# Spiking layer and mixture of experts: late groups in three rounded passes, gating on ScalarE, and three moves of small steps

## The chip, the core and the metric

One of the eight cores of a Trainium2 chip runs the whole program. Its engines are TensorE (PE, with its weight loads as PEld), VectorE (DVE), ScalarE (ACT), GpSimd (POOL) and SyncE (SP), which issues most DMAs. The metric is the device time of one launch in microseconds (us); the median of three runs stands for a kernel.

## The reference

The input is x (16 x 256 tokens of 256 channels, float32). Two layers are added to it, one after the other.

The first adds spikes: with rates = relu(x) / 1000, the potential is the running sum of the rates over the tokens plus a start value from `cond`, and a token gets 1 / 0.001 times the difference of the floors of two neighbouring potentials. Call the result x1.

The second is a mixture of experts on the 4096 tokens of x1:

```
shared = silu(x1 @ w1) * (x1 @ w3) @ w2                 # 256 -> 512 -> 256
s      = sigmoid(concat(x1, cond) @ router_W)           # 8 experts
top 2 of s + bias; gates = s of the two, divided by their sum
routed = sum over the two of gate * (gelu(x1 @ W1e[e]) @ W2e[e])
out    = x1 + (shared + routed) / 3
```

## The kernel before

The tokens are cut into eight groups of 512 (`GT`). PE multiplies in two ways. A float32 product is recorded as two instructions. A rounded product (`float32r`) is one, and accuracy is kept by three passes (`three`): every operand is split into a rounded high part and the rest, and high x high, low x high and high x low are added up in PSUM.

**Early groups 0 to 3** (`shared(g)`): for each of four blocks b of 128 hidden channels, `up(g, b)` makes two halves of 512 columns (w1 into one PSUM bank, w3 into another; six passes each), ACT takes silu of the first (`silu`), DVE multiplies (`hid`, line 1133), and `down(g, b)` adds the block's part of the output with float32 products into `ps_d`, four token tiles by 256 columns. The order on PE is up 0, up 1, up 2, down 0, up 3, down 1, down 2, down 3. `finish(g)` on DVE (line 1036) adds a third of `ps_d` to the rows. Between these steps, at places written out by hand, PE also turns the rows of later groups (`to_rows`, lines 1260 and 1261, copied to SBUF by `copy_rows` on ACT, line 570), and counts the places of the tokens per expert for one of four routes (`ranks(r)`, lines 1272 to 1274, which waits for DVE's `prefix`, line 869). DVE works through a stream of small steps (spikes, routing) by a budget of us written in `FILL` and `EXPERT_FILL`. ACT also splits each group's x1 (`split`, line 553, with `split_lo` on DVE, line 1010) and the weights (`split_w`, lines 539 and 540) as their DMAs land. POOL scatters rows into the experts' slots (`scatter`, line 434).

**Expert steps**: 36 steps of two tiles of 128 slots, as a pipeline. In step s PE transposes tile pair s (`to_channels`, line 1370, into bank `ps_x[s % 2]`), multiplies pair s - 1 with the first expert matrix, transposes the gelu of pair s - 2 (line 1411), and multiplies pair s - 3 with the second matrix. ACT and DVE make the high and low parts in between (lines 701, 1156, 710, 1172), and POOL scatters the outputs y to DRAM (`scatter_y`, line 449). Ranks of routes 2 and 3 stand at the end of steps 1 and 8. Step 1 waits for `finish(3)`, since its bank is one that `finish(3)` reads.

**Late groups 4 to 7** run the same `shared(g)`, with nothing beside it on PE. SP loads y back in units of 256 tokens (`load_y`, five buffers `yv`), and DVE's `unit(n)` does four `scalar_tensor_tensor` of 256 columns: y times its gate (one value per partition) plus the row, for two choices and two tiles (line 1054). `fill_late` says behind which block each of the 16 units stands; SP stores each finished unit, and the next load into its buffer waits for it. Group 7's last two units of output wait for `finish(7)`, which ends the program but for their stores.

Each engine runs its own instructions in the order written; semaphores order the engines against each other. So an instruction that waits holds back all that is behind it on its engine.

Of the kernel before, what the change touches and what calls it, by code (L numbers as in the profile page):

```python
# [4 lines left out]
P = 128  # L5
# [7 lines left out]
def build_spiking_moe(nc, x_t, cond_t, router_w, router_b, w_all, out, x_slots, y_rows):  # L13
    F32 = mybir.dt.float32
# [48 lines left out]
    with ctx:  # L63
# [90 lines left out]

        rates = [front[:, 0, c, :] for c in range(CC)]
# [19 lines left out]
        ps_x, ps_h = [ps[0], ps_d[0]], [ps[2], ps_d[1]]  # L175
# [46 lines left out]
        s_up = sem("up_done")  # L222
        s_act = sem("silu_made")
        s_hid = sem("hidden_made")
        s_wdown = sem("w_down_loaded")
        s_down = sem("down_done")
# [13 lines left out]
        s_yv = [sem(f"y_loaded{n}") for n in range(YR)]  # L240
        s_cmid = sem("first_choice_added")
# [4 lines left out]
        CONSTS, GATE_STEPS = 21, 12  # L246

# [145 lines left out]
        def _(pool):  # L393
# [119 lines left out]
            for k in range(NCHUNK):  # L513
                pool.wait_ge(s_wlo[k], 16)

        @block.scalar
        def _(act_e):
# [59 lines left out]
            def silu(g, b):  # L577
                act_e.wait_ge(s_up, g * SB + b + 1)
# [8 lines left out]
            def beside(g, at):  # L587
# [23 lines left out]
                elif g == 1:  # L611
# [11 lines left out]
                    elif at == 6:  # L623
                        copy_rows(2, 1)
                    elif at == 7:
                        split(2)
                        copy_rows(3, 0)
# [37 lines left out]
            def shared(g):  # L665

                for b in range(SB):
# [4 lines left out]
                    if g < NS:  # L672
                        beside(g, 2 * b + 1)
                    elif b == SB - 1 and g + 1 < NG:
                        split(g + 1)
# [20 lines left out]
            def experts():  # L696
                for s in range(STEPS + 3):
                    if s < STEPS:
                        act_e.wait_ge(s_ext, s + 1)
                        after(act_e, s_eup, s - 1)  # L700
                        nc.scalar.activation(xt_hi[s % 2].rearrange("p c s -> p (c s)"), ps_x[s % 2][:, :],  # L701
# [10 lines left out]
                    if 3 <= s:  # L712
# [4 lines left out]
                        nc.scalar.activation(y_sb[(s - 3) % YB], down_bank[s - 3][:, :], ACT.Copy).then_inc(s_ey, 1)  # L717
                    if s == STEPS + 2:
                        silu(NS, 0)
# [24 lines left out]
        def _(dve):  # L744
# [736 lines left out]
```

## Time and profile before

| | us |
|---|---|
| median of three runs | 338.25 (337.38 to 339.94) |
| profiled execution | 337.02 |
| its span, first to last instruction | 334.9 |
| mean granted clock of TensorE | 0.99 of full |
| busy: PE / PEld / DVE / ACT / POOL | 306.2 / 277.5 / 218.1 / 172.7 / 156.5 |

Times in the trace count from the start of the span. In the chain of waits PE has 70% of the span, DVE 12%. The early groups run to about 104 us, the expert steps to about 259, the late groups to the end. A busy PE is not PE at its peak, since matmuls are pipelined; how much a stage costs is better read from the starts of like instructions.

### The profile page before, as it was taken

The numbers are of one execution on the slowest core, as the hardware profiler recorded it, in microseconds if no ns is written. First come the engines' busy times: TensorE is split into PE (matmuls) and PEld (weight loads), VectorE is DVE, ScalarE is ACT, GpSimd is POOL, SyncE is SP. The second block draws the span as 40 slices with busy tenths as digits, with TensorE's granted clock in tenths as the row PEclk, the third lists the DMA queues.
The fourth block names the chain that finished last, engine by engine and source line by source line (L and its number), as shares of the span: only waits on it lengthen the run. The fifth ranks groups of instructions, "written<-read, shape, count | busy, mean of one in ns | idle before, by whom it ended". The sixth has DMA issues, their size and how long they took to land.

```text
span 334.9 us, 6758 instructions
## 1 busy us (share of the span) xinstructions
PE 306.2 (91%) x1948; PEld 277.5 (83%) x1948; DVE 218.1 (65%) x512; ACT 172.7 (52%) x303; POOL 156.5 (47%) x180
## 2 busy tenths in 40 slices
PE   0599999989998799879999899999999989999995
PEld 0488888868886699879999899999999868888884
DVE  4888879789878998459744344544431197866662
ACT  5759863973667475835555465756555211212020
POOL 3401115878864047546777777777777200000000
PEclk9999999997999999979999999999999999999999
DMA  6899665467996335433676565555322489847011
GB/s 188 166 360 205 170 140 162 134 203 162 307 185 206 98 95 143 146 112 120 169 221 208 181 216 176 171 177 173 135 104 110 135 297 339 284 154 219 2 63 63
DMA packets 36353, 57.79 MB, mean 173 GB/s; under 512 B 7520, under 2 KB 22880, under 8 KB 36320
## 3 DMA queue, kind: packets, MB, share of 16 engines
q1 hardware_dynamic: 27056, 30.03, 30.4%
q0 software_dynamic: 9264, 27.34, 27.3%
q8 instruction: 18, 0.29, 0.4%
q14 instruction: 15, 0.12, 0.1%
HBM read 33.15 MB, written 24.20 MB: 171 GB/s over the span
## 4 chain that ended last, share of the span: by engine, by line
PE 70%; DVE 12%; issue 6%; DMA 5%; POOL 3%; ACT 3%; SPq 1%; DVEq 0%; POOLq 0%; ACTq 0%
PE ps_d L1244 14%; PE ps L1217 12%; PE ps L1219 12%; PE ps L1218 12%; POOL x_slots L434 2%; PE ps L1411 2%; PE ps_d L1411 2%; PE ps L1370 2%; PE ps_t L1217 1%; DVE front L777 1%; PE ps_d L1370 1%; PE ps_r L1219 1%; DVE x L783 1%; PE ps_t L1219 1%; PE ps_r L1217 1%
## 5 line engine op out<-in xcount | busy, mean ns | idle before, releaser
L434 POOL DMA_INDIRECT x_slots<-base,slot_i x64 | 68.0, 1063 | 40.8 <-issue 22.8
L1217 PE MATMUL ps<-w_hi,parts 128*128 x192 | 58.7, 306 | 3.7 <-DVE parts L1156 1.3
L1244 PE MATMUL ps_d<-w_down,works 128*128 128x256 f32 x240 | 56.3, 386 | 1.6 <-DVE works L1133 1.6
L1219 PE MATMUL ps<-w_lo,parts 128*128 x192 | 54.7, 285 | 0.0
L1218 PE MATMUL ps<-w_hi,parts 128*128 x192 | 54.4, 283 | 0.0
L1217 PE MATMUL ps<-x_hi,w_hi 128*128 128x512 f32 x128 | 54.0, 422 | 0.0
L1244 PEld LDWEIGHTS ps_d<-w_down,works 128*128 128x128 f32 x240 | 46.3, 195 | 8.8 <-DVE works L1133 2.0
L580 ACT ACTIVATE works<-ps 128x512 f32<-128x512 f32 x32 | 19.0, 594 | 65.9 <-PE ps L1219 64.2
L1219 PE MATMUL ps<-x_lo,w_hi 128*128 128x512 f32 x128 | 51.2, 400 | 0.0
L1218 PE MATMUL ps<-x_hi,w_lo 128*128 128x512 f32 x128 | 51.0, 398 | 0.0
L449 POOL DMA_INDIRECT y_rows<-front,y_row x40 | 39.2, 981 | 12.2 <-issue 10.4
L1217 PEld LDWEIGHTS ps<-w_hi,parts 128*128 128x128 f32 x192 | 36.8, 192 | 4.6 <-issue 4.6
L449 POOL DMA_INDIRECT y_rows<-works,y_row x32 | 31.5, 985 | 14.8 <-issue 7.9
L1218 PEld LDWEIGHTS ps<-w_hi,parts 128*128 128x128 f32 x192 | 36.9, 192 | 0.0
L1219 PEld LDWEIGHTS ps<-w_lo,parts 128*128 128x128 f32 x192 | 36.7, 191 | 0.0
L1133 DVE TENSOR_TENSOR works<-works,ps 128x512 f32<-128x512 f32 x30 | 20.5, 685 | 20.8 <-ACT works L580 20.7
L1219 PEld LDWEIGHTS ps<-x_lo,w_hi 128*128 128x128 f32 x128 | 24.3, 190 | 5.8
L1218 PEld LDWEIGHTS ps<-x_hi,w_lo 128*128 128x128 f32 x128 | 24.6, 192 | 5.2
L1217 PEld LDWEIGHTS ps<-x_hi,w_hi 128*128 128x128 f32 x128 | 24.5, 191 | 5.2
L1156 DVE TENSOR_TENSOR parts<-ps_d,parts 128x512 fp32r<-128x512 f32 x18 | 12.4, 686 | 18.6 <-ACT parts L701 18.6
L402 POOL DMA_DIRECT2D w_lo<-w_all x9 | 8.7, 966 | 32.0 <-ACT w_lo L540 31.9
L706 ACT ACTIVATE works<-ps 128x512 f32<-128x512 f32 x24 | 14.4, 599 | 17.1 <-PE ps L1219 17.1
(156 smaller groups left out, 645.8 us busy)
## 6 DMA issues: line engine op xcount, KB each, us to landing
xg<-x_slots SPq DMA_DIRECT2D x72, 129.0 KB
w_lo<-w_all POOLq DMA_DIRECT2D x9, 512.0 KB, 6.5
front<-y_rows SPq DMA_DIRECT2D x9, 512.0 KB, 5.5
x<-x_t SPq DMA_DIRECT2D x16, 256.0 KB, 5.1
xg<-w_all POOLq DMA_DIRECT2D x8, 512.0 KB, 7.7
out<-base SPq DMA_DIRECT2D x16, 256.0 KB, 2.8
xg<-y_rows SPq DMA_DIRECT2D x7, 512.0 KB, 4.7
x_slots<-zeros SPq DMA_DIRECT2D x1, 1024.0 KB, 8.7
```

Source lines behind the costliest of these rows:

```text
L434: nc.gpsimd.indirect_dma_start(x_slots, bass.IndirectOffsetOnAxis(ap=slot_i[:, k, r * RT + t:r * RT + t + 1], axis=0), base[:, rows_at(g) ...
L449: nc.gpsimd.indirect_dma_start(y_rows, bass.IndirectOffsetOnAxis(ap=y_row[:, 2 * s + u:2 * s + u + 1], axis=0), y_sb[s % YB][:, u * C:(u + ...
L580: nc.scalar.activation(act[:, b % 2, :], ps[2 * (b % 2)][:, :], ACT.Silu).then_inc(s_act, 1)
L706: nc.scalar.activation(gelu[:, (s - 1) % 2, :], up_bank[s - 1][:, :], ACT.Gelu).then_inc(s_ege, 1)
L1133: nc.vector.tensor_tensor(hid_of(g, b), act[:, b % 2, :], ps[2 * (b % 2) + 1][:, :], ALU.mult).then_inc(s_hid, 1)
L1156: nc.vector.tensor_tensor(xt_lo[s % 2].rearrange("p c s -> p (c s)"), ps_x[s % 2][:, :], xt_hi[s % 2].rearrange("p c s -> p (c s)").bitcas ...
L1217: nc.tensor.matmul(out, x_hi, w_hi, start=start, stop=False, skip_group_check=True)
L1218: nc.tensor.matmul(out, x_lo, w_hi, start=False, stop=False, skip_group_check=True)
L1219: return nc.tensor.matmul(out, x_hi, w_lo, start=False, stop=stop, skip_group_check=True)
L1244: last = nc.tensor.matmul(ps_d[t // 2][:, (t % 2) * C:(t % 2 + 1) * C], hid_of(g, b)[:, t * P:(t + 1) * P], w_down[:, b * C:(b + 1) * C], ...
L1370: last = nc.tensor.transpose(ps_x[s % 2][:, c * 2 * P + u * P:c * 2 * P + (u + 1) * P], xg[:, s % XR, u, c * P:(c + 1) * P], ident)
L1411: last = nc.tensor.transpose(ps_h[s % 2][:, m * 2 * P + u * P:m * 2 * P + (u + 1) * P], gelu[:, s % 2, u * C + m * P:u * C + (m + 1) * P], ...
```

## The change

- `ranks(1)` moves from between the halves of `up(2, 3)` to behind it, `ranks(2)` from step 1 to step 2 of the experts, `ranks(3)` from the end of step 8 into step 9. The second rows of group 2 are made one `down` later, and their copy on ACT behind `split(2)`.
- Step 1's transposes go to bank `ps[3]`; the wait for `finish(3)` moves to step 3.
- silu waits for the first half of `up` alone (`s_gup`), and DVE's hid for both.
- Late groups, 15 of 16 blocks: ACT rounds the hidden block (`hid_hi`), POOL subtracts (`hid_lo`), and `down` takes three rounded passes against `wd_hi` and `wd_lo`, which ACT and DVE make once in the last expert steps. Only the last block of group 7 stays float32.
- `up(g+1, 0)` moves ahead of `down(g, 3)` in the late groups.
- ACT multiplies y with the gate in place (`gate_y`, 64 of 128 x 256), four to six behind each block from block 3 of group 4 on (`GATED_AT`); `unit` becomes two plain additions of 512 columns, and the units move to later blocks (`UNITS_AT`), the last three behind block 3 of group 7.

```diff
+        wd_hi, wd_lo = [parts[:, 2 * n:2 * n + 2, :].rearrange("p n s -> p (n s)") for n in (0, 1)]
+        hid_hi, hid_lo = parts[:, 4:6, :], parts[:, 6:8, :]
...
-        ps_x, ps_h = [ps[0], ps_d[0]], [ps[2], ps_d[1]]
+        ps_x = [ps[0], ps[3]] + [ps[0], ps_d[0]] * (STEPS // 2 - 1)
+        ps_h = [ps[2], ps_d[1]]
...
+        GATED_AT = {(NS, 3): 5, (NS + 1, 0): 5, (NS + 1, 1): 4, (NS + 1, 2): 6, (NS + 1, 3): 5,
+                    (NS + 2, 0): 5, (NS + 2, 1): 4, (NS + 2, 2): 6, (NS + 2, 3): 5, (NS + 3, 0): 5,
+                    (NS + 3, 1): 4, (NS + 3, 2): 6, (NS + 3, 3): 4}
+        UNITS_AT = {(NS + 1, 0): (0,), (NS + 1, 1): (1,), (NS + 1, 2): (2,), (NS + 1, 3): (3,),
+                    (NS + 2, 0): (4, 5), (NS + 2, 1): (6,), (NS + 2, 2): (7,), (NS + 2, 3): (8,),
+                    (NS + 3, 0): (9, 10), (NS + 3, 1): (11,), (NS + 3, 2): (12,), (NS + 3, 3): (13, 14, 15)}
...
+            for g in range(NS, NG):
+                for b in range(SB - (g == NG - 1)):
+                    pool.wait_ge(s_hhi, (g - NS) * SB + b + 1)
+                    nc.gpsimd.tensor_tensor(hid_lo[:, b % 2, :], hid_of(g, b), hid_hi[:, b % 2, :].bitcast(F32),
+                                            ALU.subtract).then_inc(s_hlo, 1)
...
-                act_e.wait_ge(s_up, g * SB + b + 1)
+                act_e.wait_ge(s_gup, g * SB + b + 1)
...
-                    elif at == 6:
-                        copy_rows(2, 1)
                     elif at == 7:
                         split(2)
+                        copy_rows(2, 1)
...
-                    elif b == SB - 1 and g + 1 < NG:
-                        split(g + 1)
+                    else:
+                        if b == SB - 1 and g + 1 < NG:
+                            split(g + 1)
+                        if (g, b) != (NG - 1, SB - 1):
+                            hid_rounded(g, b)
+                        gated = sum(v for at, v in GATED_AT.items() if at < (g, b))
+                        for i in range(gated, gated + GATED_AT.get((g, b), 0)):
+                            gate_y(i)
+
+            def gate_y(i):
+
+                n, k, t = i // 4, i // 2 % 2, i % 2
+                u = UNIT_AT[n]
+                act_e.wait_ge(s_gate, GATE_STEPS)
+                act_e.wait_ge(s_yv[n % YR], 16 * (n // YR + 1))
+                row = yv[n % YR][:, 2 * t + k, :]
+                nc.scalar.activation(row, row, ACT.Copy, scale=gate[:, k, 2 * u + t:2 * u + t + 1]
+                                     ).then_inc(s_ygate, 1)
+
+            def hid_rounded(g, b):
+
+                act_e.wait_ge(s_hid, g * SB + b + 1)
+                if g == NS and b < 2:
+                    act_e.wait_ge(s_edn, STEPS)
+                else:
+                    act_e.wait_ge(s_down, g * SB + b - 1)
+                nc.scalar.activation(hid_hi[:, b % 2, :], hid_of(g, b), ACT.Copy).then_inc(s_hhi, 1)
 
             def experts_beside(s):
...
+                    if s == STEPS:
+                        act_e.wait_ge(s_eup, STEPS)
+                        act_e.wait_ge(s_wdown, 16)
+                        nc.scalar.activation(wd_hi, w_down[:, :], ACT.Copy).then_inc(s_wdhi, 1)
...
-                par, seen, at = n % YR, n // YR + 1, home_of(u // 2) + 2 * (u % 2)
...
-                dve.wait_ge(s_gate, GATE_STEPS)
-                dve.wait_ge(s_yv[par], 16 * seen)
-                for k in range(2):
-                    if k == 1:
-                        dve.wait_ge(s_cmid, n + 1)
-                    for t in range(2):
-                        tile = base[:, at + t, E:E + C]
-                        last = nc.vector.scalar_tensor_tensor(tile, yv[par][:, 2 * t + k, :],
-                                                              gate[:, k, 2 * u + t:2 * u + t + 1], tile,
-                                                              ALU.mult, ALU.add)
-                    last.then_inc(s_cmid if k == 0 else s_comb, 1)
+                dve.wait_ge(s_ygate, 4 * (n + 1))
+                tile = base[:, at:at + 2, E:E + C]
+                chosen_y = yv[par].rearrange("p (t k) c -> p t k c", t=2)
+                nc.vector.tensor_tensor(tile, chosen_y[:, :, 0, :], tile, ALU.add).then_inc(s_cmid, 1)
+                dve.wait_ge(s_cmid, n + 1)
...
+                    dve.wait_ge(s_up, g * SB + b + 1)
...
-                n = {(4, 3): 0, (4, 4): 1, (4, 5): 2, (4, 7): 3, (5, 1): 4, (5, 3): 5, (5, 4): 6, (5, 5): 7,
-                     (5, 7): 8, (6, 1): 9, (6, 3): 10, (6, 5): 11, (6, 7): 12, (7, 1): 13, (7, 3): 14,
-                     (7, 5): 15}.get((g, at))
-                if n is not None:
-                    unit(n)
+                if at % 2 == 1:
+                    for n in UNITS_AT.get((g, at // 2), ()):
+                        unit(n)
...
+            dve.wait_ge(s_wdhi, 1)
+            nc.vector.tensor_tensor(wd_lo, w_down[:, :], wd_hi.bitcast(F32), ALU.subtract).then_inc(s_wdlo, 1)
...
+                    last.then_inc(s_gup if half == 0 else s_up, 1)
...
+                rounded = g >= NS and (g, b) != (NG - 1, SB - 1)
+                if rounded:
+                    pe.wait_ge(s_hlo, (g - NS) * SB + b + 1)
+                    pe.wait_ge(s_wdlo, 1)
                 for t in range(TT):
-                    last = nc.tensor.matmul(ps_d[t // 2][:, (t % 2) * C:(t % 2 + 1) * C], hid_of(g, b)[:, t * P:(t + 1) * P],
-                                            w_down[:, b * C:(b + 1) * C], start=b == 0 and t % 2 == 0,
-                                            stop=b == SB - 1, skip_group_check=True)
+                    dst = ps_d[t // 2][:, (t % 2) * C:(t % 2 + 1) * C]
+                    first, toks, cols = b == 0 and t % 2 == 0, slice(t * P, (t + 1) * P), slice(b * C, (b + 1) * C)
+                    if not rounded:
+                        last = nc.tensor.matmul(dst, hid[:, b, toks], w_down[:, cols], start=first,
+                                                stop=b == SB - 1, skip_group_check=True)
+                    else:
+                        last = three(dst, hid_hi[:, b % 2, toks], hid_lo[:, b % 2, toks], wd_hi[:, cols],
+                                     wd_lo[:, cols], first, b == SB - 1)
                 last.then_inc(s_down, 1)
...
-                if g != NS:
+                if g < NS:
                     up(g, 0)
...
-                if g == 2:
-                    up(2, 3, (0,))
-                    ranks(1)
-                    up(2, 3, (1,))
-                else:
-                    up(g, 3)
+                up(g, 3)
                 if g == 0:
                     to_rows(1, 0)
-                elif g == 1:
-                    to_rows(2, 1)
+                elif g == 2:
+                    ranks(1)
                 elif g == 3:
                     to_rows(5, 1)
                 down(g, 1)
                 if g == 0:
                     to_rows(1, 1)
+                elif g == 1:
+                    to_rows(2, 1)
                 down(g, 2)
                 if g == 1:
                     to_rows(3, 0)
+                elif NS <= g < NG - 1:
+                    pe.wait_ge(s_xlo, g + 2)
+                    up(g + 1, 0)
                 down(g, 3)
...
-                if s == 1:
+                if s == 2:
                     ranks(2)
...
-                elif s == 8:
-                    ranks(3)
...
-                    if s == 1:
+                    if s == 3:
                         pe.wait_ge(s_base, 2 * NS)
...
+                    elif s == 9:
+                        ranks(3)
...
```

## Rows read from the trace of the kernel before

**Rows 1.** waits of PE: engine, tile, line, for whom: us in total, times, longest.

```profile
PE ps_r L1272 <- DVE prefix L869: 4.0, 3, 2.1
...
PE ps_d L1244 <- DVE works L1133: 1.6, 1, 1.6
```

**Rows 2.** windows of 8 us: busy per engine (instructions), PEclk, DMA share, GB/s.

```profile
74.00:82.00 8.00, 8.00 (x33) 6.70 (x33) 6.65 (x27) 1.54 (x2) 6.78 (x9) 0.79 0.56 119
...
146.00:154.00 8.00, 8.00 (x58) 8.00 (x58) 4.13 (x16) 3.02 (x6) 2.33 (x3) 0.79 0.38 111
...
268.00:276.00 8.00, 6.36 (x29) 5.19 (x28) 7.72 (x16) 1.54 (x2) 0.00 (x0) 1.00 0.88 294
```

**Rows 3.** chain of waits, late groups: start us, us, engine, tile, line, instructions.

```profile
289.50 5.18 PE ps_d L1244 x24
...
307.56 5.18 PE ps_d L1244 x24
```

**Rows 4.** timeline of PE, last expert step: start us, us, engine, line, operation.

```profile
256.43 0.28 PE L1217 MATMUL ps_r<-w_hi,parts 128*128 x1
...
257.86 0.40 PE L1217 MATMUL ps<-x_hi,w_hi 128*128 128x512 f32 x1
```

**Rows 5.** timeline of PE around the ranks; idle before it and releaser in brackets.

```profile
73.61 0.43 PE L1272 MATMUL ps_r<-member,earlier 128*128 128x64 f32 x2 [1.34 <-DVE prefix L869]
...
74.31 0.48 PE L1217 MATMUL ps<-x_hi,w_hi 128*128 128x512 f32 x1
...
82.44 0.58 PE L1217 MATMUL ps<-x_hi,w_hi 128*128 128x512 f32 x1
...
89.13 0.39 PE L1260 MATMUL ps_t<-mix,x 128*128 128x136 f32 x2
...
89.97 0.48 PE L1217 MATMUL ps<-x_hi,w_hi 128*128 128x512 f32 x1
...
145.80 0.43 PE L1272 MATMUL ps_r<-member,earlier 128*128 128x64 f32 x2 [2.13 <-DVE prefix L869]
...
151.81 0.60 PE L1370 MATMUL ps<-mix,xg 128*128 128x128 f32 x4
...
153.66 0.60 PE L1411 MATMUL ps<-mix,works 128*128 128x128 f32 x4
```

**Rows 6.** timeline of POOL, where it starts again.

```profile
152.25 1.01 POOL L449 DMA_INDIRECT y_rows<-works,y_row  x1 [5.37 <-PE ps L1219]
```

**Rows 7.** timeline of ACT in group 3.

```profile
84.79 1.06 ACT L539 ACTIVATE w_hi<-xg 128x1024 fp32r<-128x1024 f32 x1 [0.61 <-DMA xg<-w_all]
...
87.18 0.39 ACT L570 ACTIVATE base<-ps_t 128x272 f32<-128x272 f32 x1
```

**Rows 8.** timeline of DVE, expert step 1.

```profile
108.71 0.66 DVE L1156 TENSOR_TENSOR parts<-ps_d,parts 128x512 fp32r<-128x512 f32 x1
```

**Rows 9.** groups by line and form, ACT: busy us, mean ns, idle before.

```profile
L532 ACT ACTIVATE front<-front,cond 128x257 int32<-128x257 f32 x32 | 14.3, 501 | 6.5 <-issue 5.9 <-DVE front L759 0.6
...
L570 ACT ACTIVATE base<-ps_r 128x272 f32<-128x272 f32 x16 | 6.4, 397 | 0.8 <-PE ps_r L1261 0.3
...
L553 ACT ACTIVATE x_hi<-x 128x1024 fp32r<-128x1024 f32 x7 | 7.3, 1050 | 0.0
```

**Rows 10.** timeline of ACT, four activations with a pointer bias.

```profile
119.22 1.70 ACT L532 ACTIVATE front<-front,cond 128x257 int32<-128x257 f32 x4
```

**Rows 11.** timeline of all engines, the end of group 7.

```profile
325.66 0.60 ACT L580 ACTIVATE works<-ps 128x512 f32<-128x512 f32 x1 [3.91 <-PE ps L1219]
...
326.29 0.69 DVE L1133 TENSOR_TENSOR works<-works,ps 128x512 f32<-128x512 f32 x1 [2.11 <-ACT works L580]
...
330.84 1.29 DVE L1036 SCALAR_TENSOR_TENSOR base<-ps_d,base 128x512 f32<-128x512 f32 x2 [3.87 <-PE ps_d L1244]
```

**Rows 12.** groups by line and form, DVE.

```profile
L1010 DVE TENSOR_TENSOR x_lo<-x,x_hi 128x1024 fp32r<-128x1024 f32 x7 | 8.5, 1221 | 2.2 <-ACT x_hi L553 2.2
```

**Rows 13.** groups by line and form, POOL.

```profile
L479 POOL TENSOR_SCALAR_AFFINE_SELECT mix<-mix 128x128 f32<-128x128 f32 x1 | 0.3, 294 | 0.0
```

More of the change, by code:

```diff
@@ L222, in build_spiking_moe @@
         s_up = sem("up_done")
+        s_gup = sem("gate_half_up_done")
         s_act = sem("silu_made")
         s_hid = sem("hidden_made")
+        s_hhi = sem("hidden_hi_made")
+        s_hlo = sem("hidden_lo_made")
         s_wdown = sem("w_down_loaded")
+        s_wdhi = sem("w_down_hi_made")
+        s_wdlo = sem("w_down_lo_made")
         s_down = sem("down_done")
@@ L240, in build_spiking_moe @@
         s_yv = [sem(f"y_loaded{n}") for n in range(YR)]
+        s_ygate = sem("y_gated")
         s_cmid = sem("first_choice_added")
@@ L700, in experts @@
                         after(act_e, s_eup, s - 1)
-                        nc.scalar.activation(xt_hi[s % 2].rearrange("p c s -> p (c s)"), ps_x[s % 2][:, :],
+                        nc.scalar.activation(xt_hi[s % 2].rearrange("p c s -> p (c s)"), ps_x[s][:, :],
                                              ACT.Copy).then_inc(s_exhi, 1)
@@ L1041, in unit @@
                 u = UNIT_AT[n]
-                par, seen, at = n % YR, n // YR + 1, home_of(u // 2) + 2 * (u % 2)
+                par, at = n % YR, home_of(u // 2) + 2 * (u % 2)
                 if u // 2 < NG - 1:
@@ L1046, in unit @@
                     dve.wait_ge(s_scat[u // 4], 16 * 2 * RT)
-                dve.wait_ge(s_gate, GATE_STEPS)
-                dve.wait_ge(s_yv[par], 16 * seen)
-                for k in range(2):
-                    if k == 1:
-                        dve.wait_ge(s_cmid, n + 1)
-                    for t in range(2):
-                        tile = base[:, at + t, E:E + C]
-                        last = nc.vector.scalar_tensor_tensor(tile, yv[par][:, 2 * t + k, :],
-                                                              gate[:, k, 2 * u + t:2 * u + t + 1], tile,
-                                                              ALU.mult, ALU.add)
-                    last.then_inc(s_cmid if k == 0 else s_comb, 1)
+                dve.wait_ge(s_ygate, 4 * (n + 1))
[3 more added lines that the diff above has]
+                dve.wait_ge(s_cmid, n + 1)
+                nc.vector.tensor_tensor(tile, chosen_y[:, :, 1, :], tile, ALU.add).then_inc(s_comb, 1)
             def stream():
@@ L1155, in experts @@
                         after(dve, s_eup, s - 1)
-                        nc.vector.tensor_tensor(xt_lo[s % 2].rearrange("p c s -> p (c s)"), ps_x[s % 2][:, :],
+                        nc.vector.tensor_tensor(xt_lo[s % 2].rearrange("p c s -> p (c s)"), ps_x[s][:, :],
                                                 xt_hi[s % 2].rearrange("p c s -> p (c s)").bitcast(F32),
@@ L1234, in up @@
                                      c == 0, c == CC - 1)
-                if 1 in halves:
-                    last.then_inc(s_up, 1)
+                    last.then_inc(s_gup if half == 0 else s_up, 1)
             def down(g, b):
@@ L1369, in to_channels @@
                     for c in range(CC):
-                        last = nc.tensor.transpose(ps_x[s % 2][:, c * 2 * P + u * P:c * 2 * P + (u + 1) * P],
+                        last = nc.tensor.transpose(ps_x[s][:, c * 2 * P + u * P:c * 2 * P + (u + 1) * P],
                                                    xg[:, s % XR, u, c * P:(c + 1) * P], ident)
```

## The prediction

> **What bounds the kernel now.** I read the waits of TensorE (PE) first. After the start little is lost: three waits at `ranks` (4.0 us together) and one at the first late group's last `down` (1.6 us) are the largest [rows 1]. Then the clock by stretches: twice a wait at `ranks` was followed by a fall to the lower level (1.2 GHz). Over 8 us the mean granted clock was 0.79, so each fall cost 8 x 0.21 = 1.7 us of PE work; after the 1.6 us wait near 274 the clock stayed at 1.00 [rows 2]. Last the chain of waits in the late groups: group 5's last three `down` blocks start at 289.50 and group 6's at 307.56, a period of 18.06 us, all of it PE [rows 3]. So a late group is PE's, and whatever takes PE's place there sets the end.
>
> **One down block.** Three float32 blocks take 5.18, one 1.73 us [rows 3]. Twelve rounded 256-column products run from 256.43 to 257.86, 1.43 us, weight loads included [rows 4]; a three-pass block is also twelve such products. It saves 0.30, and 15 blocks save 4.5 us of PE. One `up` block takes (18.06 - 4 x 1.73) / 4 = 2.79.
>
> **Ranks of route 3.** PE now waits 2.13 us until 145.80 and then pays a fall of 1.7 [rows 2, 5]. In step 9, behind transposes and products (151.81 to 153.66 in the step after, 1.85 us [rows 5]), the wait shrinks to 0.3 and the fall has no cause: **-3.5 us**. Late next could be the scatter of route 3; but POOL restarts at 152.25, after 5.37 us idle, on PE's step 9 [rows 6] and moves along.
>
> **Ranks of route 1.** PE idles 1.34 us until 73.61, then comes the other fall; group 3 starts at 82.44 [rows 2, 5]. Behind the whole `up` block it becomes 72.27 + 1.40 + 0.70 (ranks, to 74.31) + 5.18 = 79.5, 2.9 earlier. Half is given back: the second rows of group 4 (89.13, 0.84 long) need the copy of the first, which ScalarE (ACT) makes from 87.18 on, behind silu and the weight split that starts at 84.79 as a weight DMA lands [rows 5, 7]. PE gets there at 79.5 + 2.79 + 0.84 + 2.79 = 85.9, waits 1.7 and goes on at 87.6: **-1.5 us**, if that DMA lands when it did (POOL issues it behind scatters that don't move).
>
> **Edits at nothing.** Step 1's transposes in another bank lose a wait, but their products need VectorE's (DVE) `xt_lo` of 108.71 to 109.37 [rows 8]; the same covers ranks of route 2, the remaining 0.5 of the 4.0. Rows of group 2 later: a `down` on either side covers the copy; at worst the 0.9 they take. The earlier silu helps DVE before group 3, and the wait at 85.9 takes it back. `wd_hi` and `wd_lo` (1.05 and 1.22 by their shape [rows 9, 12]) lie in the last expert steps, where ACT and DVE have gaps; uncovered they would push the first late `down` by 2.3.
>
> **Late groups.** The queues decide here. ACT runs, per block, silu, `hid_hi` (which waits for DVE's hid) and four to six gates; `split(g+1)` stands behind silu of block 3, and `up(g+1, 0)`, now ahead of `down(g, 3)`, needs it. DVE runs `finish(g-1)` ahead of hid of block 0. So behind `down(g-1, 3)` the work is one line from engine to engine. A gate is 128x256 with a pointer scale. Its nearest row is 128x257 with a pointer bias: 0.50 long, four in 1.70, one every 0.40 [rows 9, 10]. A copy of 128x272 without a pointer takes 0.40, one every 0.30 with the same overlap [rows 9]: the lower bound. No overlap, 0.50, is the upper. I take 0.40. A hand-over between engines is 0.03 [rows 11]; 512-column work is 0.60 on ACT (0.50 to the next) and 0.69 on DVE [rows 11]:
>
> finish 1.2, hid 0.69, so 1.9 us after `down(g-1, 3)`. `hid_hi` 0.50, five gates: 4.4. silu, hid, `hid_hi`, four gates: 7.9. silu, hid, `hid_hi`, six gates: 12.2. silu 0.50, split 1.05, `x_lo` 1.22: **15.1** [rows 9, 11, 12]. PE's own work up to `up(g+1, 0)` is 3 x 2.79 + 3 x 1.43 = **12.6**. PE waits 2.5 us in groups 5 and 6, and their period is 16.9 + 2.5 = 19.4 instead of 18.06.
>
> In group 7 hid of block 3 ends at 13.6; behind it DVE has units 13 to 15 (six adds of 0.69, 4.0) and finish 1.3: 18.9. The last half of `up(4, 0)` starts at 257.86 and ends at 259.3 [rows 4]; 259.3 + 16.9 + 2 x 19.4 + 18.9 = 333.9, where the last finish now ends at 332.1 [rows 11]: **+1.8 us**. The 4.5 saved, and the 1.6 us wait of group 4, go to the line through ACT and a longer tail.
>
> POOL's subtract has no row. A one-input 128x128 select takes 0.29 [rows 13]; four times that is 1.2, with two inputs 2.4, the upper end; DVE's 0.69 for the shape is the lower. I take 1.2. The tightest user is `down(g, 2)`: `hid_hi` is ready at 9.9, PE comes at 11.2. At 2.4 that block starts 1.1 late, inside the 2.5 us wait: nothing at either end.
>
> Two rules bear on it. The Trainium skill ("GPSIMD Engine Reference", 3.1 Elementwise) measures 4497 ns for a 2048-element add; scaled to 512 that is an estimate of 1.1 us, and the sum stays. The Trainium skill ("SBUF — State Buffer", Who interferes with whom) says that a DVE instruction with two SBUF inputs and a POOL instruction that reads SBUF block each other; no run here shows it, and the sum would be 1.6 higher.
>
> **The sum.** 337.0 (own time; span 334.9) - 3.5 - 1.5 + 1.8 = 333.8 with no fall of the clock. Three waits are new: 1.7 in group 3, 2.5 twice. Of the waits of 1.3, 1.6 and 2.1 us above, two were followed by a fall. I count one fall of 1.7: 335.5. The runs' median lies 1.2 above this execution; I say **335.8**.
>
> **Rivals.**
> *Short gates (0.25).* One every 0.30: the line is 1.5 shorter per group, PE waits 1.0 and the tail shrinks as much: late groups 4.5 better, 333.8 - 4.5 = 329.3. For it: the lower bound is a row. Against: the row with a pointer is nearer.
> *Slower (0.15).* Gates don't overlap, because each has two waits ahead of it: 0.50. Place: the fifteen gates on ACT between hid 0 and split. Price 1.5 per group, 4.5 over three, and the 2.5 us waits become 4.0 with a fall after each: 333.8 + 4.5 + 3.4 = 341.7. It decides from about 0.48 per gate with no fall, from 0.40 if all three waits are followed by one.
> *The shared port (0.1).* DVE's adds (two inputs in SBUF) and POOL's subtract take turns. Where two units stand behind one hid (blocks (6, 0) and (7, 0)) the next hid comes 0.8 late: 333.8 + 1.6 = 335.4, with one fall 337.1. It is what the Trainium skill ("SBUF — State Buffer") states, as named above. For it: both work at that time. Against: hid itself reads PSUM.
> *Early moves worth less (0.05).* The weight DMA lands as late as PE gains: 337.
>
> **Chances.** The forecast has 0.45, from 333.8 (no fall) to 338.9 (three); nearly half of it lies below 334.9, which is 1% under the median, about what a measurement tells from no change. Faster: 0.2 + 0.25 = 0.45. Same: 0.25 + 0.1 + 0.03 = 0.38. Slower: 0.17. The range 329 to 341 takes in the short gates and most of the slower case; the forecast's own is 333.8 to 338.9.
>
> **What would show it.** In the changed profile: a wait of PE for `x_lo` of about 2.5 us ahead of `up(6, 0)` and `up(7, 0)`; gates every 0.40; down blocks of 1.43; no wait at `ranks` of routes 1 and 3; the last finish behind units 13 to 15, not behind PE. I am wrong if the late period is 16.9 (gates hidden), if `ranks` still stalls, or if `down` waits for POOL's subtract.

## The result and the profile after

| | us |
|---|---|
| changed kernel, median of 4 runs | 340.98 (340.54 to 342.05) |
| kernel before, beside it, 4 runs | 337.81 (336.11 to 339.94) |
| ratio, 95% interval | 1.013 (1.009 to 1.017) |
| profiled execution of the changed kernel | 340.54, span 338.8 |

The forecast was 335.8, a little faster. The kernel became 1.3% slower, so the direction was wrong. Ratios and their intervals, here and below, leave out the few executions that fell into a slower state, so they are not the plain quotients of the medians. The two profiled spans differ by 338.8 - 334.9 = 3.9 us. The first view is the timeline of PE in the changed kernel (start us, us, engine, line, operation; in brackets the idle time before and its releaser), at the rows that answer to [rows 4, 5].

```profile
73.91 0.33 PE L1325 MATMUL ps_r<-member,earlier 128*128 128x64 f32 x2
...
79.57 0.59 PE L1262 MATMUL ps<-x_hi,w_hi 128*128 128x512 f32 x1
...
91.07 0.47 PE L1313 MATMUL ps_t<-mix,x 128*128 128x136 f32 x2 [4.65 <-ACT base L591]
...
108.00 1.04 PE L1423 MATMUL ps<-mix,xg 128*128 128x128 f32 x8
...
258.32 0.40 PE L1262 MATMUL ps<-x_hi,w_hi 128*128 128x512 f32 x1
```

In the kernel before, the transposes of expert step 0 start here (timeline of PE):

```profile
104.38 0.60 PE L1370 MATMUL ps<-mix,xg 128*128 128x128 f32 x4
```

The 3.9 us are then: up to step 0, 108.00 - 104.38 = +3.6; from step 0 to the last half of `up(4, 0)`, 150.3 against 257.86 - 104.38 = 153.5 [rows 4], -3.2; from there to the end of the last finish, 77.2 against 74.3 [rows 4, 11], +2.9; the last stores behind it, +0.5.

**Group 3.** `ranks` of route 1 no longer stalls, and group 3 starts at 79.57, as forecast (79.5). Then PE waits 4.65 us, not 1.7, for ACT's copy of group 4's rows. The timelines of ACT, POOL and SP in the changed kernel show what the copy stands behind:

```profile
88.15 1.06 ACT L560 ACTIVATE w_hi<-xg 128x1024 fp32r<-128x1024 f32 x1 [4.20 <-DMA xg<-w_all]
...
90.54 0.39 ACT L591 ACTIVATE base<-ps_t 128x272 f32<-128x272 f32 x1
```

```profile
53.99 1.94 POOL L450 DMA_INDIRECT x_slots<-base,slot_i  x1 [4.81 <-issue]
...
79.20 0.97 POOL L413 DMA_DIRECT2D xg<-w_all  x1
...
79.32 0.80 SPq L296 DMA_DIRECT2D x<-x_t  x2
```

The weights of chunk 8 are split at 88.15, where they were split at 84.79 [rows 7]. POOL issues their load at 79.20. The kernel before issued it at 77.78 and had it 7.0 us later; here it takes 9.0. Right beside it, 0.1 us behind, SP issues two loads of x (group 7's); in the kernel before they came 1.9 us behind (its timelines of POOL and SP):

```profile
77.78 0.98 POOL L397 DMA_DIRECT2D xg<-w_all  x1
...
79.65 1.09 SPq L280 DMA_DIRECT2D x<-x_t  x2
```

The windows of 8 us (columns as in [rows 2]) show the fall of the clock behind the long wait, and none where `ranks` of route 3 stood:

```profile
92.00:100.00 8.00, 8.00 (x35) 6.79 (x35) 7.62 (x22) 4.92 (x9) 6.19 (x6) 0.80 0.83 163
...
144.00:152.00 8.00, 7.71 (x66) 7.50 (x66) 6.91 (x25) 4.36 (x9) 4.40 (x5) 1.00 0.35 127
```

**Late groups.** The timeline of PE of the changed kernel has two waits in each of groups 5 and 6. The first is ahead of `down(g, 2)`, which waits for POOL's subtract (the releaser is shown as "issue"); the second is for `x_lo` ahead of `up(g+1, 0)`:

```profile
288.59 0.36 PE L1262 MATMUL ps_d<-parts 128*128 128x256 f32 x1 [0.62 <-issue]
...
291.83 0.50 PE L1262 MATMUL ps<-x_hi,w_hi 128*128 128x512 f32 x1 [1.58 <-DVE x_lo L1059]
...
308.60 0.36 PE L1262 MATMUL ps_d<-parts 128*128 128x256 f32 x1 [1.08 <-issue]
...
311.85 0.50 PE L1262 MATMUL ps<-x_hi,w_hi 128*128 128x512 f32 x1 [1.59 <-DVE x_lo L1059]
```

That is 2.2 and 2.7 us a group (forecast 2.5), and the period is 311.85 - 291.83 = 20.0 us (forecast 19.4). That is 3.1 above PE's own 16.9; the two waits, as recorded, make up 2.7 of it. The timelines of ACT, DVE and POOL in group 6 and at the end show the parts:

```profile
298.26 0.63 ACT L720 ACTIVATE parts<-works 128x512 fp32r<-128x512 f32 x1 [4.14 <-DVE works L1178]
...
306.62 2.49 ACT L710 ACTIVATE front<-front,gate 128x256 f32<-128x256 f32 x6
```

```profile
299.47 1.79 DVE L1099 TENSOR_TENSOR base<-xg,base 128x512 f32<-128x512 f32 x1
301.29 0.69 DVE L1101 TENSOR_TENSOR base<-xg,base 128x512 f32<-128x512 f32 x1
301.90 0.68 DVE L1178 TENSOR_TENSOR works<-works,ps 128x512 f32<-128x512 f32 x1
...
334.23 1.28 DVE L1085 SCALAR_TENSOR_TENSOR base<-ps_d,base 128x512 f32<-128x512 f32 x2
```

```profile
298.97 1.74 POOL L534 TENSOR_TENSOR parts<-works,parts 128x512 fp32r<-128x512 f32 x1 [6.04 <-ACT parts L720]
```

Six gates take 2.49, one every 0.40, the value taken from [rows 9, 10]. A down block takes 1.42 (`down(5, 3)` runs from 294.72 to 296.14), as forecast (1.43). ACT idles 4.14 us ahead of `hid_hi` of block 0, with gates behind it. One of DVE's adds takes 1.79 instead of 0.69. It starts 0.50 us after POOL's subtract (298.97 to 300.71) and ends 0.55 us behind the subtract's end; the three other long adds of this kernel end 0.53 to 0.55 us behind the end of a subtract too.

### The profile page after: what moved, and what is told of

Read it like the earlier page. It is cut to its first block, busy times and chain, and to the rows that moved or that the text cites. A ratio compares the mean times of both kernels' runs of the same rounds, so it can differ in the third digit from the quotient of the medians.

```text
span 338.8 us, 7048 instructions
## 1 busy us (share of the span) xinstructions
PE 300.8 (89%) x2008; PEld 274.7 (81%) x2008; DVE 217.5 (64%) x481; ACT 207.4 (61%) x383; POOL 182.3 (54%) x195
## 4 chain that ended last, share of the span: by engine, by line
PE 52%; issue 10%; DVE 9%; ACT 9%; POOL 6%; DMA 5%; ACTq 1%; SPq 0%; DVEq 0%; POOLq 0%
PE ps L1262 10%; PE ps L1264 9%; PE ps L1263 9%; POOL x_slots L450 5%; PE ps_d L1295 4%; ACT front L710 3%; DMA xg<-w_all 3%; PE ps L1464 2%; DVE works L1178 2%; PE ps L1423 2%; PE ps_d L1464 2%; PE ps_r L1264 1%; PE ps_t L1264 1%; PE ps_r L1262 1%; PE ps_t L1262 1%
## 5 line engine op out<-in xcount | busy, mean ns | idle before, releaser
L450 POOL DMA_INDIRECT x_slots<-base,slot_i x64 | 68.8, 1075 | 42.8 <-issue 21.9
L1262 PE MATMUL ps<-w_hi,parts 128*128 x192 | 58.1, 303 | 5.4 <-DVE parts L1199 3.0
L1262 PE MATMUL ps<-x_hi,w_hi 128*128 128x512 f32 x128 | 53.2, 415 | 3.7 <-DVE x_lo L1059 3.2
L1263 PE MATMUL ps<-w_hi,parts 128*128 x192 | 53.8, 280 | 0.0
L534 POOL TENSOR_TENSOR parts<-works,parts 128x512 fp32r<-128x512 f32 x13 | 21.8, 1679 | 40.5 <-ACT parts L720 40.5
L1262 PEld LDWEIGHTS ps<-w_hi,parts 128*128 128x128 f32 x192 | 36.2, 188 | 6.6 <-issue 6.6
L465 POOL DMA_INDIRECT y_rows<-works,y_row x32 | 32.2, 1007 | 11.8 <-issue 7.9
L1263 PEld LDWEIGHTS ps<-w_hi,parts 128*128 128x128 f32 x192 | 36.3, 189 | 0.0
L1262 PEld LDWEIGHTS ps<-x_hi,w_hi 128*128 128x128 f32 x128 | 24.8, 194 | 9.4 <-DVE x_lo L1059 3.6
L1295 PE MATMUL ps_d<-w_down,works 128*128 128x256 f32 x136 | 31.5, 380 | 0.1
L1263 PEld LDWEIGHTS ps<-x_hi,w_lo 128*128 128x128 f32 x128 | 24.8, 194 | 4.9
L1295 PEld LDWEIGHTS ps_d<-w_down,works 128*128 128x128 f32 x136 | 25.3, 190 | 3.6 <-DVE works L1178 0.3
L751 ACT ACTIVATE works<-ps 128x512 f32<-128x512 f32 x24 | 14.4, 599 | 16.7 <-PE ps L1264 16.7
L1313 PE MATMUL ps_t<-mix,x 128*128 128x136 f32 x32 | 7.1, 304 | 18.1 <-DVE x L832 13.1
```

Of the source, the lines that this page charges most:

```text
L450: nc.gpsimd.indirect_dma_start(x_slots, bass.IndirectOffsetOnAxis(ap=slot_i[:, k, r * RT + t:r * RT + t + 1], axis=0), base[:, rows_at(g) ...
L465: nc.gpsimd.indirect_dma_start(y_rows, bass.IndirectOffsetOnAxis(ap=y_row[:, 2 * s + u:2 * s + u + 1], axis=0), y_sb[s % YB][:, u * C:(u + ...
L534: nc.gpsimd.tensor_tensor(hid_lo[:, b % 2, :], hid_of(g, b), hid_hi[:, b % 2, :].bitcast(F32), ALU.subtract).then_inc(s_hlo, 1)
L751: nc.scalar.activation(gelu[:, (s - 1) % 2, :], up_bank[s - 1][:, :], ACT.Gelu).then_inc(s_ege, 1)
L1262: nc.tensor.matmul(out, x_hi, w_hi, start=start, stop=False, skip_group_check=True)
L1263: nc.tensor.matmul(out, x_lo, w_hi, start=False, stop=False, skip_group_check=True)
```

## The experiments

**The late groups alone.** All early moves are undone, so the early part and the experts are those of the kernel before.

```diff
-  ranks(1) behind up(2, 3); ranks(2) in step 2; ranks(3) in step 9; ps_x[1] = ps[3]
+  ranks(1), (2), (3), rows of group 2, step 1's bank and wait: as before
-                act_e.wait_ge(s_gup, g * SB + b + 1)
+                act_e.wait_ge(s_gup if g >= NS else s_up, g * SB + b + 1)
```

> The late groups of the changed kernel alone: ranks of routes 1 to 3, step 1, the rows of group 2 and the start of silu in the early groups stand as before. Theory A (the late change loses by itself, the line over ScalarE and VectorE): group 4 starts near 258 as before, the late part takes 80.5 us as in the changed kernel and not 77.0, and the time is about 3.5 above the kernel before, 341. Rival F (the late change is about even and the early moves lose): the late part takes 77 us, and the time is that of the kernel before.

Measured: 340.89 against 336.87, ratio 1.011 (1.007 to 1.015). From the last half of `up(4, 0)` (258.70) to the end of the span (338.8) it takes 80.1 us, against 80.5 in the changed kernel and 77.0 before. The late change loses 3 to 4 us by itself; rival F is out.

**Gates and units spread.** The same work on ACT and DVE, in other places.

```diff
-  GATED_AT, behind hid_hi of blocks 0, 1, 2, 3 of a late group: 5, 4, 6, 5
+  GATED_AT: 7 ahead of hid_hi of block 0; 4, 2, 7 behind blocks 1, 2, 3
-  UNITS_AT: two units behind block 0 of groups 6 and 7, three behind the last block
+  UNITS_AT: one behind most blocks, two behind (5, 3), (6, 3), (7, 2) and (7, 3)
```

> The changed kernel with the gates of a late group moved on ScalarE: 7 ahead of the rounding of block 0's hidden values (where ScalarE waits 4.1 us), 4, 2 and 7 behind those of blocks 1, 2 and 3, and the units of VectorE spread so that two and not three stand ahead of the last finish. Theory D (the line over ScalarE and VectorE sets the period): up(6, 0) and up(7, 0) no longer wait for x_lo, the period falls from 20.0 to 16.9 us, the last finish comes about 15.7 instead of 19.3 us behind down(6, 3), and the time is about 331. Rival E (the subtract on POOL and the port it shares with VectorE set it): the waits stay above 1.5 us a group, and the time is about 338.

Measured: 332.55 against 337.50, ratio 0.983 (0.979 to 0.987): 8.4 below the changed kernel. The stretch from `up(4, 0)` to the end of the span is 71.4 us (260.51 to 331.9). Two windows of PE, ACT and DVE, first of this kernel, then of the changed one (columns as in [rows 2]):

```profile
280.00:296.00 16.00, 16.00 (x94) 14.08 (x93) 13.24 (x17) 12.56 (x27) 6.30 (x4) 1.00 0.59 167
296.00:312.00 16.00, 16.00 (x92) 13.95 (x91) 13.92 (x17) 12.66 (x28) 6.31 (x4) 1.00 0.72 241
```

```profile
280.00:296.00 16.00, 13.80 (x82) 11.93 (x81) 8.28 (x11) 12.13 (x27) 6.44 (x4) 1.00 0.53 165
296.00:312.00 16.00, 13.33 (x76) 11.38 (x75) 11.56 (x16) 11.75 (x26) 6.05 (x4) 1.00 0.72 230
```

PE is never idle, and `down(g, 3)` starts at 294.19 and 311.05 in groups 5 and 6:

```profile
294.19 0.28 PE L1267 MATMUL ps_d<-parts 128*128 128x256 f32 x1
...
311.05 0.28 PE L1267 MATMUL ps_d<-parts 128*128 128x256 f32 x1
```

The period is 16.86, PE's own 16.9. So rival E is out: POOL's subtracts are still there, and nine of DVE's adds still take 1.19 to 1.79, two of them here (timeline of DVE):

```profile
291.02 1.79 DVE L1104 TENSOR_TENSOR base<-front,base 128x512 f32<-128x512 f32 x1
...
300.77 1.67 DVE L1106 TENSOR_TENSOR base<-xg,base 128x512 f32<-128x512 f32 x1
```

The order of the gates and units was the limit. Gates on ACT and units on DVE moved together here; what each is worth alone was not tried.

**The subtract on DVE.**

```diff
-  pool.wait_ge(s_hhi, ...); nc.gpsimd.tensor_tensor(hid_lo, hid, hid_hi, subtract)
+  dve.wait_ge(s_hhi, ...);  nc.vector.tensor_tensor(hid_lo, hid, hid_hi, subtract)   # ahead of the units
```

> The changed kernel with the subtract that makes hid_lo on VectorE, ahead of the units, and not on POOL. Theory M (VectorE's adds with two inputs in SBUF wait while POOL subtracts): none of the adds of the units takes more than 0.75 us, where seven or more of the first ones take 1.8 now; VectorE gets 0.69 a block in exchange, so the time stays within 2 us of 341. Rival N (the long adds come from transfers that write SBUF at that time): adds of 1.8 us remain.

Measured: 344.57 against 336.11, ratio 1.026 (1.021 to 1.031). Groups of DVE by line and form in the late part (count, busy us, mean ns, idle before), first of this kernel, then of the changed one:

```profile
L1094 DVE TENSOR_TENSOR base<-front,base 128x512 f32<-128x512 f32 x9 | 6.2, 685 | 0.0
```

```profile
L1099 DVE TENSOR_TENSOR base<-front,base 128x512 f32<-128x512 f32 x9 | 8.4, 929 | 0.0
```

All 32 adds take 0.68 or 0.69; in the changed kernel four take 1.78 or 1.79 (the expectation's "seven or more" was a miscount). So the long adds come from POOL's subtract, and N is out. The time missed the expected band of 2 us around 341. DVE now waits for `hid_hi` ahead of its units (9.1 us idle in all), and PE waits for `x_lo` 2.4 and 2.6 us, but the late part of the profiled execution takes 80.7 us, about the 80.5 of the changed kernel. That execution (342.51) lies 2.0 above the changed kernel's by what stands ahead of the experts: step 0 starts at 109.67 and not at 108.00. Why the other three executions took 344.3 to 345.7, at a mean granted clock of 0.978 or 0.979, no trace shows.

**ranks of route 1 and rows of group 2, each put back in the changed kernel.**

```diff
-                up(g, 3)                      # ranks(1) behind it for g == 2
+                up(2, 3, (0,)); ranks(1); up(2, 3, (1,))
```

> The changed kernel with ranks of route 1 back between the halves of up(2, 3); everything else stays. Theory A (that move alone turned PE's 2.9 us into a wait for ScalarE's weight split in group 3): the 4.65 us wait at the rows of group 4 goes, the old 1.3 us wait at ranks comes back, expert step 0 starts near 104.4 instead of 108.0, and the time is about 337.4. Rival B (the rows of group 2, made later, hold back POOL's scatters and the weight transfers behind them, whatever ranks do): the weights still land near 88, PE still waits about 2 us at the rows of group 4, and the time is about 339.5.

Measured: 341.47 (ratio 1.011, 1.006 to 1.015). The split of chunk 8 stays at 88.14, and PE waits 3.39 us there besides 0.94 at `ranks`. A fails: with `ranks` back the weights are still late. B foresaw that, but its 339.5 was too low. (Another cause can make them late as well; the last rows of the table below tell.)

```diff
-                        split(2); copy_rows(2, 1)          # at 7
+                        copy_rows(2, 1)                    # at 6; to_rows(2, 1) behind up(1, 3)
```

> The changed kernel with the second rows of group 2 and their copy back where they were. Theory A: no change but for 0.5 us, about 341, and the weight split in group 3 still starts near 88. Rival B: POOL issues the weights 1.3 us earlier, the split starts near 85, the 4.65 us wait shrinks to about 1.5, and the time is about 337.5.

Measured: 341.53 (1.011, 1.006 to 1.015). Chunk 8 is issued at 78.67 and split at 87.17, 1.0 us earlier than in the changed kernel; PE waits 3.87. The time doesn't gain, so the rows are not the cause by themselves.

**The copies ahead of the weight splits.**

```diff
-  ACT: split_w(8); silu(3, 0); copy_rows(4, 0); silu(3, 1); copy_rows(4, 1); split_w(9)
+  ACT: silu(3, 0); copy_rows(4, 0); silu(3, 1); copy_rows(4, 1); split_w(8); silu(3, 2); split_w(9)
```

> The changed kernel with ScalarE's copies of group 4's rows ahead of the two weight splits (8 and 9) that stand behind them now. Theory A: PE's 4.65 us wait in group 3 goes, and with it the fall of the clock behind it (1.7 us); step 0 starts near 102 and the time falls by up to 6, to about 335. Rival C (the experts can't start earlier, since routing on VectorE or the tiles' transfers end last): step 1 still starts near 108, PE waits there instead, and the time is 339 to 341.

Measured: 336.41 against 337.50, ratio 0.997 (0.993 to 1.001), 4.6 below the changed kernel. The wait of 4.65 is gone, and the granted clock is 1.00 from 86 to 100. Timeline of PE, then a window of 8 us behind that wait (columns as in [rows 2]):

```profile
103.95 1.19 PE L1423 MATMUL ps<-mix,xg 128*128 128x128 f32 x8 [2.73 <-DMA xg<-x_slots]
```

```profile
104.00:112.00 8.00, 6.95 (x34) 6.21 (x35) 6.29 (x18) 4.60 (x7) 1.48 (x2) 0.57 0.46 153
```

Step 0 starts at 103.95 and not at 102: of the gain, 2.7 us turn into a wait for the first tiles, as rival C had it in part. And the fall of the clock does not go in this execution, as A said; it moves behind that wait, where 8 us at a mean clock of 0.57 cost 3.4 us of PE work.

**Where the weights' delay comes from.** Three kernels: silu of the early groups as before; group 7's x held back; both.

```diff
-                act_e.wait_ge(s_gup, g * SB + b + 1)
+                act_e.wait_ge(s_gup if g >= NS else s_up, g * SB + b + 1)
```

> The changed kernel with silu of the early groups waiting for the whole up block again. Theory H (the earlier silu shifts VectorE's work onto POOL's scatters, which then issue the weights of chunk 8 later): POOL issues them at 77.8 as before instead of 79.2, they are split near 85, PE's wait in group 3 shrinks by 2 to 3 us, and the time is about 338. Rival (POOL's issue is late for another reason): the split stays near 88, about 341.

```diff
+                if g == NG - 1:
+                    sp.wait_ge(s_w[NCHUNK - 2], 16)
                 sp.dma_start(x1k[n][:, c, :], x_t[c, :, bass.ds(g * GT, GT)])
```

> The changed kernel with the two loads of group 7's x held back until chunk 8 of the weights has landed. Theory J (the weights are late because these loads, which start at the same time, share the DMA engines with them): chunk 8 lands about 7.0 us behind its issue instead of 9.0, the split starts near 86, PE's wait in group 3 shrinks by 2 us, and the time is about 339. Rival K (the scatters ahead in POOL's queue hold the weights): the landing stays at 9 us, and the time is about 341.

> The changed kernel with silu of the early groups as before and the loads of group 7's x held back until chunk 8 has landed. Theory A (POOL's issue and the shared transfer together make the weights late): chunk 8 is issued at 78 and lands within 7.5 us, PE's wait at the rows of group 4 is 1.7 to 2.2 us instead of 4.65, and the time is about 338. Rival (something else, such as the scatters ahead in POOL's queue, holds the weights): the wait stays above 3 us, and the time is 340.

And the kernel before with `ranks(1)` alone behind `up(2, 3)`:

> The kernel before with ranks of route 1 alone moved behind up(2, 3). Theory A (PE and VectorE come 2 to 3 us earlier, so the loads of group 7's x start closer to the weights and share the DMA engines with them): chunk 8 is issued at 78 and lands 8 us or more later, PE waits 2.5 to 3.5 us at the rows of group 4, a fall of the clock follows, and the time is 0 to 1 us above the kernel before. The forecast's term (the weights land when they did): a wait of 1.7 us and a time 1.5 below the kernel before.

| kernel | load issued | split starts | between | PE's wait | ratio to before |
|---|---|---|---|---|---|
| before | 77.78 | 84.79 | 7.0 | none | 1 |
| changed | 79.20 | 88.15 | 9.0 | 4.65 | 1.013 |
| silu as before | 78.14 | 86.95 | 8.8 | 3.24 | 1.009 (1.004 to 1.013) |
| x held back | 78.96 | 86.85 | 7.9 | 3.59 | 1.011 (1.007 to 1.014) |
| both | 78.04 | 86.20 | 8.2 | 2.57 | 1.004 (0.999 to 1.008) |
| before, ranks(1) moved | 78.06 | 87.02 | 9.0 | 3.38 | 1.005 (1.001 to 1.009) |

Each line is one profiled execution. The kernels with the spread gates and with the subtract on DVE are the changed kernel up to here; they issued the load at 78.53 and 78.98, had it 9.8 us later, and PE waited 5.50 and 5.54. So differences of less than 1 us between the lines say little. Rows behind two of them: timelines of POOL and PE with silu as before, then of PE with `ranks(1)` alone moved:

```profile
53.38 1.03 POOL L450 DMA_INDIRECT x_slots<-base,slot_i  x1 [4.82 <-issue]
...
89.87 0.79 PE L1313 MATMUL ps_t<-mix,x 128*128 128x136 f32 x2 [3.24 <-ACT base L591]
```

```profile
89.93 0.53 PE L1260 MATMUL ps_t<-mix,x 128*128 128x136 f32 x2 [3.38 <-ACT base L570]
```

With the late silu the first scatter takes 1.03 us and not 1.94 (so in all eight traces of either kind), and POOL issues the weights 1.1 us earlier. Of that, only 0.5 is the silu's: from the first scatter to the issue it is 24.8 us with the late silu and in the kernel before, 25.2 with the early one; the rest is that the scatters themselves began at 53.38 and not at 53.99, and their begin differs by 0.7 us between kernels that are alike up to there. So theory H holds, at a smaller size than the 2 to 3 us of the wait that it named. Holding the x loads back takes 0.6 to 1.1 us off the transfer: J in part. Over all traces with a landing, the transfer takes 7.0 to 7.3 us in the four where x is issued 1.6 to 2.2 us behind the weights, 8.5 to 9.8 in the eight where it is 1.3 or less, but 7.9 and 8.2 in the two where x is held back. So what stands near the load counts, and x is not all of it.

Together the wait shrinks to 2.57, between the two numbers that were expected. The last row settles the term itself: alone, on the kernel before, with silu as it was, the move of `ranks(1)` already brings the late weights; it gains nothing and loses 0.5%. So that move is enough to make them late; and with `ranks(1)` back, the other early moves are enough as well (silu and the rows of group 2, not parted there). That is why putting one back gave nothing.

**ranks of route 3 alone**, on the kernel before.

```diff
-                elif s == 8:
-                    ranks(3)                  # end of step 8
+                    elif s == 9:
+                        ranks(3)              # inside step 9
```

> The kernel before with ranks of route 3 alone moved into step 9. Theory A (this step was priced right): the 2.1 us wait and the fall of the clock behind it go, and the time is 3.0 to 3.5 us below the kernel before, about 334.3. Rival G (the fall comes at another wait, or the wait moves on to the step after): a gain of 1.5 at most, 336.

Measured: 334.27 against 336.87, ratio 0.992 (0.988 to 0.996): 2.6 us. Timeline of PE:

```profile
146.43 0.43 PE L1272 MATMUL ps_r<-member,earlier 128*128 128x64 f32 x2 [0.29 <-DVE prefix L869]
...
183.03 0.66 PE L1370 MATMUL ps_d<-mix,xg 128*128 128x128 f32 x4 [0.37 <-DMA xg<-x_slots]
...
189.05 0.66 PE L1370 MATMUL ps<-mix,xg 128*128 128x128 f32 x4 [2.08 <-DMA xg<-x_slots]
```

The wait at `ranks` shrinks by 1.8, and the granted clock is 1.00 from 146 to 154. But from step 0 to the last half of `up(4, 0)` this execution takes 151.6 us against 153.5, only 1.9 less: 1.7 come back at the waits for tiles (0.37 and 2.08, where the kernel before has one, below). In the three traces with `ranks` of route 3 in its old place these waits take 0.7 to 1.1 us, in the thirteen with it moved 1.0 to 2.5. So rival G, that the wait moves on, is right in part.

```profile
189.92 0.66 PE L1370 MATMUL ps<-mix,xg 128*128 128x128 f32 x4 [0.73 <-DMA xg<-x_slots]
```

**Both repairs, and the early groups as before.**

```diff
  (1) spread gates and units + copies ahead of the weight splits
  (2) spread gates and units + ranks(1), rows of group 2 and silu as before
  (3) as (1), silu of the early groups as before
```

> The changed kernel with both repairs: ScalarE's copies of group 4's rows ahead of the weight splits, and the gates and units of the late groups spread. Theory A (the two losses are in different stages and independent): the gains of 4.6 and 8.4 us add up, about 328. Rival C (the early repair only moves the wait to the tiles' transfers): 331 or more.

> The changed kernel with the spread gates and units, and with the early groups as before (ranks of route 1, rows of group 2, silu); ranks of routes 2 and 3 and step 1 stay moved. Theory A (the early moves brought nothing, ranks of route 3 brought 2.6 and the late part with spread gates 5.6): 337.2 - 2.6 - 5.6 = 329.0, and PE has no wait above 0.5 us at the rows of group 4. Rival L (the early moves are worth their 2.9 us once the late part is in order): above 331.

> As the kernel with both repairs, and silu of the early groups waits for the whole up block again. Theory H (the earlier silu costs about 1 us through POOL's scatters): about 1 us below that kernel, 327. Rival: no difference, since the split of the weights is no longer ahead of what PE waits for.

Measured, against 336.11: (1) 326.66, ratio 0.972 (0.966 to 0.978); (2) 328.23, 0.976 (0.971 to 0.981); (3) 326.76, 0.972 (0.967 to 0.977). The gains add up, C is out, and (1) beats both kernels. (2) shows that without the late weights, the change with its gates spread gains 7.9 us. (3) equals (1): once the copies stand ahead of the split, the earlier silu costs nothing. The waits of PE in (1), from 60 to 125 us, are those of the first expert steps, and 0.9 at one pair of rows:

```profile
PE ps L1267 <- DVE parts L1204: 2.8, 3, 1.1
...
PE ps_t L1318 <- ACT base L591: 0.9, 1, 0.9
```

## Why the prediction was wrong, step by step

**Ranks of route 1: the step that failed.** The forecast was -1.5, "if that DMA lands when it did (POOL issues it behind scatters that don't move)". Group 3 started on time, and the wait at the copy was there, as named. But the weights were split 3.36 us later, so that the wait was 4.65 and not 1.7. The scatters did move: the earlier silu, costed at nothing, makes them longer and delays POOL's issue by about 0.5 us (that DVE's work beside them does it is likely, not shown). And the load shares the DMA engines with x loads that now start beside it (0.6 to 1.1). About 1 us of the longer transfer remains unexplained: with both causes away it still takes 8.2 instead of 7.0, and what else shares that time was not tried. The rival "early moves worth less", with 0.05, was the right place at too small a chance and too small a price: it stopped at no gain, where the stage lost 3.6 with the fall of the clock.

**The fall of the clock.** One fall of 1.7 was counted; there was one, behind the 4.65 us wait. The waits of the late groups, which were the other candidates, were followed by none. That the number fits is in part luck, since the kernel doesn't fix it. Behind the same wait in group 3 the loss of PE work was 1.7 us here and 3.4 in the kernels with the spread gates and with the subtract on DVE. And the wait of 1.34 at `ranks` of route 1, which a fall followed in the kernel before [rows 2, 5], was followed by none with the late groups alone (timeline of PE, then a window of 8 us):

```profile
74.06 0.43 PE L1326 MATMUL ps_r<-member,earlier 128*128 128x64 f32 x2 [1.34 <-DVE prefix L919]
```

```profile
74.00:82.00 8.00, 7.94 (x39) 6.96 (x40) 6.48 (x27) 1.65 (x3) 6.94 (x8) 1.00 0.51 106
```

Of fifteen executions of the kernel before, run beside four of the experiments, the three with a mean granted clock of 0.998 or more took 334.9 to 335.7, the four with 0.990 or less 338.0 to 339.5. So the two falls that the prediction read from one execution, and priced as gone for good, were not there in every execution.

**Ranks of route 3.** Forecast -3.5; alone it measured -2.6 (interval 1.3 to 4.1). The wait fell to 0.29, as forecast (0.3), and the fall behind it went. The mechanism was right, the size in part: "moves along" was too kind to the tiles behind it, whose waits took 1.7 back in the profiled execution. Among executions with a mean granted clock of 0.998 or more, which 7 of 10 reached here and 8 of 31 of the kernel before, the gain is 1.9 (333.6 against 335.5), the wait alone.

**Edits at nothing.** Step 1's bank, ranks of route 2 and `wd_hi` cost nothing that the traces show. The earlier silu was the wrong one on this list: its cover was looked for on DVE and PE, and its price, 0.5, was on POOL.

**Late groups.** Forecast +1.8, measured +2.9, and +0.5 for the last stores. The line from engine to engine was the right mechanism: gates 0.40, `x_lo` ending 15.7 us behind `down(5, 3)` (forecast 15.1), last finish 19.3 behind `down(6, 3)` (18.9). Most of the missing 1.1 is the port: twice an add of 1.79 held the next hid back, which came 0.5 us after its silu in groups 6 and 7. The prediction had this as a rival of its own, at 0.8 each (for which it shows no working; the traces give 0.5), and not as a term; both happen at once. The rule of the Trainium skill ("SBUF — State Buffer", Who interferes with whom), that a DVE instruction with two SBUF inputs and a POOL instruction that reads SBUF block each other, agrees with the trace here: 1.79 us with the subtract on POOL, 0.69 without. The subtract itself took 1.7 beside DVE's work, where 1.2 was taken, and `down(g, 2)` did wait for it, a sign of being wrong that the prediction had named; this moved PE's wait to an earlier place and added nothing, as said. With the subtract on DVE the earlier wait is gone or 0.3, and the wait for `x_lo` is 2.4 and 2.6, about the 2.2 and 2.7 of both together here.

**The slower rival** (gates of 0.50) gave the right sign by a mechanism that didn't happen.

**The sum**, with the measured terms, without the falls: -3.2 for the expert steps, +2.95 for the longer wait on top of the -1.5, +2.9 and +0.5 for the late part; with one fall of 1.7 this is 337.0 - 3.2 - 1.5 + 2.95 + 3.4 + 1.7 = 340.35, and the profiled run took 340.54. Set beside the forecast, stage by stage: group 3 lost 3.6 where -1.5 and a fall of 1.7 make 0.2, a miss of 3.4; the late part lost 3.4 where 1.8 was forecast, a miss of 1.6; the expert steps gained 3.2 where 3.5 was forecast, a miss of 0.3. And the last step of the sum was short: the median lies 1.2 above the profiled execution, as the prediction says, but 335.5 was raised by 0.3 only; with all of it the same terms give 336.7.

## What to carry to other kernels

A wait that PE can be moved past is worth only the slack of the next thing that PE meets; read where that thing's data comes from, down to the queue and the transfer, and don't hold a landing time fixed when the work beside its issue moves. Where one engine's idle time stands right ahead of its filler work, as ACT's 4.14 us ahead of the gates, the order is wrong: the filler goes into the wait, and with the units moved too, the late part with the same instructions then took 71.4 us instead of 80.5 (77.0 before the change). Mechanisms that can hold at once are terms of one sum, not rivals. And a fall of the clock that is seen in one execution is not a fixed cost of a wait: read it in several executions before it is priced as a gain.

## What the hardware showed unexpectedly

- POOL's scatter takes 0.96 to 1.03 us where it is shortest, and up to 2.06 (with silu as before). The same first scatter took 1.94 with the early silu and 1.03 with the late one. The traces suggest that it depends on what DVE does beside it; this is not shown.
- POOL's subtract and DVE's add of two SBUF tiles exclude each other: 1.79 against 0.69 for the add, which ends 0.53 to 0.55 behind the subtract; 1.7 for a subtract of 128x512 beside DVE's work, 1.3 for four early ones. With spread gates the same collisions, nine of them, cost PE nothing.
- The length of PE's wait alone doesn't decide on the clock: waits of 1.34 and 2.13 us were followed by the lower level (mean 0.79 over 8 us), and a wait of 2.57 us in group 3, with both causes of the late weights away, by 1.00, as were those of up to 1.6 us in the late groups. The same wait of 1.34 us, at the same place, was followed by 0.79 in one execution and by 1.00 in another.
